# Two sets of transposes move from TensorE to transposing transfers, and the last tiles of a transformer layer are reordered

## The diff under test

The transposes of the probabilities of groups 1 to 3 and of all of `rc_tm` leave TensorE. SyncE issues each as a transposing transfer from SBUF to SBUF, one a tile, in its one queue between the stores and the loads; the copies out of PSUM on VectorE and ScalarE for these tiles are dropped. In the last group the v projection of tile 3 of the group stands behind the first two attention outputs. The last product of the last two tiles is issued by halves in the order tile 14 half 0, tile 15 half 0, tile 14 half 1, tile 15 half 1. VectorE takes the halves in the same order, and writes tile 14's output itself, ahead of the last tile's; ScalarE did that before. GpSimd's loads and additions are gated by other events.

```diff
-                    e.wait_ge(s_art, 4 * (g - 1) + s + 1)
...
             def attnout(g, s):
                 t = 4 * g + s
-                e.wait_ge(s_dpt, t // 2 + 1)
+                if g == 0:
+                    e.wait_ge(s_dpt, 1 if s == 0 else 2)
+                else:
+                    e.wait_ge(s_prT[s], 16 * g)
                 for j in (2 * s, 2 * s + 1):
                     got_v(e, g, j)
-                if s == 1:
-                    e.wait_ge(s_dpt, 2 * g + 2)
-                elif s > 1:
+                if s < 2:
+                    e.wait_ge(s_sub, 4 * g + 2 * s + 2)
...
-            def rc_transpose(g, s):
-                e.wait_ge(s_rc, 4 * g + s + 1)
-                e.wait_ge(s_dao, 2 * (4 * g + (2 if s < 2 else 3)) + 2)
-                bank = pb[4 + s].bitcast(BF16)
-                for c in range(NCH):
-                    mm = e.transpose(
-                        bank[:, c * 128:(c + 1) * 128],
-                        rcb[:, s * D + c * 128: s * D + (c + 1) * 128],
-                        ident[:, :])
-                mm.then_inc(s_pr, 1)
-            def ffn(g, s):
+            def ffn_unit(g, s, hf):
                 t = 4 * g + s
-                if t == 0:
+                if t == 0 and hf == 0:
                     e.wait_ge(s_sign, NCH)
-                e.wait_ge(s_art, t + 1)
-                for hf in range(2):
-                    j = 2 * s + hf
-                    free(j, g, got_f, got_o, g)
-                    if t == NT - 1 and hf == 1:
-                        for c, w, bank in ((512, 384, pb[3]), (896, 128, pb[4])):
-                            for kk in range(NCH):
-                                o = kk * D + c
-                                mm = e.matmul(
-                                    bank[:, 0:w],
-                                    rcf[:, s * D + kk * 128: s * D + (kk + 1) * 128],
-                                    swt[:, o:o + w],
-                                    start=(kk == 0), stop=(kk == NCH - 1))
-                            mm.then_inc(s_pf, 1)
-                        continue
+                if hf == 0:
+                    e.wait_ge(s_rcT[s], 16 * (g + 1))
+                j = 2 * s + hf
+                free(j, g, got_f, got_o, g)
+                if t == NT - 1 and hf == 1:
+                    parts = ((512, 384, pb[3]), (896, 128, pb[4]))
+                else:
+                    parts = ((hf * 512, 512, pb[j % 4]),)
...
                     q(g + 1, 0, 8)
-                    probs_transpose(g, 0)
-                    probs_transpose(g, 1)
-                    k(g + 1, 0, 2)
-                    probs_transpose(g, 2)
-                    probs_transpose(g, 3)
-                    k(g + 1, 2, 4)
+                    k(g + 1, 0, 4)
...
-                    probs_transpose(g, 0)
-                    probs_transpose(g, 1)
-                    v(g, 2)
-                    probs_transpose(g, 2)
-                    probs_transpose(g, 3)
-                    v(g, 3)
+                    for s in range(3):
+                        v(g, s)
                     attnout(g, 0)
                     attnout(g, 1)
+                    v(g, 3)
                     oproj(g, 0)
                     attnout(g, 2)
                     attnout(g, 3)
                     oproj(g, 1)
                 oproj(g, 2)
-                rc_transpose(g, 0)
                 oproj(g, 3)
-                rc_transpose(g, 1)
-                for s in range(4):
-                    ffn(g, s)
-                    if g == NG - 2 and s % 2 == 1:
+                if g == NG - 1:
+                    order = ((0, 0), (0, 1), (1, 0), (1, 1),
+                             (2, 0), (3, 0), (2, 1), (3, 1))
+                else:
+                    order = [(s, hf) for s in range(4) for hf in range(2)]
+                for s, hf in order:
+                    ffn_unit(g, s, hf)
+                    if g == NG - 2 and s % 2 == 1 and hf == 1:
                         scores(g + 1, s - 1)
                         scores(g + 1, s)
-                    if s < 2:
...
-            def resid2_last():
-                t = NT - 1
+            def resid2_last2():
+                t = NT - 2
                 sl = t % NX
                 e.wait_ge(s_sq1, t + 1)
-                for p, (c, w, bank) in enumerate(
-                        ((0, 512, pb[2]), (512, 384, pb[3]), (896, 128, pb[4]))):
-                    off = sl * D + c
-                    e.wait_ge(s_pf, 2 * t + p + 1)
+                def half(hf, bank, done):
+                    off = sl * D + hf * 512
+                    e.wait_ge(s_pf, done)
+                    e.scalar_tensor_tensor(
+                        xr[:, off:off + 512], bank[:, :],
+                        nm1[:, t:t + 1], xr[:, off:off + 512],
+                        op0=ALU.add, op1=ALU.add,
+                        accum_out=rs2[:, 2 * t + hf:2 * t + hf + 1]
+                    ).then_inc(s_z, 1)
+                def part(p, c, w, bank, done):
+                    off = (sl + 1) * D + c
+                    e.wait_ge(s_pf, done)
                     e.scalar_tensor_tensor(
                         xr[:, off:off + w], bank[:, 0:w],
-                        nm1[:, t:t + 1], xr[:, off:off + w],
+                        nm1[:, t + 1:t + 2], xr[:, off:off + w],
                         op0=ALU.add, op1=ALU.add).then_inc(s_z, 1)
-                    e.wait_ge(s_z, 2 * t + p + 1)
+                    e.wait_ge(s_z, done)
                     e.bn_stats(bns[:, 6 * p:6 * (p + 1)],
                                xr[:, off:off + w]).then_inc(s_bn, 1)
+                half(0, pb[0], 2 * t + 1)
+                e.wait_ge(s_sq1, t + 2)
+                part(0, 0, 512, pb[2], 2 * t + 2)
+                half(1, pb[1], 2 * t + 3)
+                e.wait_ge(s_z, 2 * t + 3)
+                e.tensor_scalar(
+                    nm2[:, t:t + 1], rs2[:, 2 * t:2 * t + 1],
+                    rs2[:, 2 * t + 1:2 * t + 2], -1.0 / D,
+                    op0=ALU.add, op1=ALU.mult).then_inc(s_nm2, 1)
+                part(1, 512, 384, pb[3], 2 * t + 4)
+                part(2, 896, 128, pb[4], 2 * t + 5)
...
                     resid2(t)
+                    resid2(t + 1)
                     out(t)
-                    resid2(t + 1)
-                    resid2(t + 2)
-                    resid2_last()
+                    resid2_last2()
+                    out(t + 2)
                     out_last()
...
+            def probs_transpose(t):
+                s = t % 4
+                e.wait_ge(s_prb, t + 1)
+                e.dma_start(
+                    bass.AP(prT, s * 512, [[4 * 512, 128], [128, 4], [1, 128]]),
+                    prb[:, s * 512:(s + 1) * 512].rearrange(
+                        "p (c f) -> p c f", c=4),
+                    transpose=True).then_inc(s_prT[s], 16)
+            def rc_transpose(t):
+                s = t % 4
+                e.wait_ge(s_rc, t + 1)
+                e.dma_start(
+                    bass.AP(rcf, s * D, [[4 * D, 128], [128, 8], [1, 128]]),
+                    rcb[:, s * D:(s + 1) * D].rearrange(
+                        "p (c f) -> p c f", c=8),
+                    transpose=True).then_inc(s_rcT[s], 16)
+            def store(t):
+                sl = t % NX
+                if t == NT - 3:
+                    e.wait_ge(s_aout, 1)
+                else:
+                    e.wait_ge(s_out, t + 1 if t < NT - 3 else t)
+                e.dma_start(y_h[t * 128:(t + 1) * 128, :],
+                            xr[:, sl * D:(sl + 1) * D]).then_inc(s_y[sl], 16)
+            for t in range(4):
+                rc_transpose(t)
             e.wait_ge(s_dq1, 8)
             for t in range(4, NX):
                 load_x(t)
-            for t in range(NT - 1):
-                sl = t % NX
-                if t < NT - 3:
-                    e.wait_ge(s_out, t + 1)
+            for g in range(NG):
+                t = 4 * g
+                if g == 0:
+                    for s in range(4):
+                        store(t + s)
+                    for s in range(4):
+                        probs_transpose(t + 4 + s)
+                elif g == 1:
+                    store(t)
+                    store(t + 1)
+                    probs_transpose(t + 4)
+                    probs_transpose(t + 5)
+                    store(t + 2)
+                    probs_transpose(t + 6)
+                    store(t + 3)
+                    probs_transpose(t + 7)
+                elif g == 2:
+                    store(t)
+                    probs_transpose(t + 4)
+                    probs_transpose(t + 5)
+                    store(t + 1)
+                    probs_transpose(t + 6)
+                    probs_transpose(t + 7)
+                    store(t + 2)
+                    store(t + 3)
                 else:
-                    e.wait_ge(s_aout, t - (NT - 3) + 1)
-                e.dma_start(y_h[t * 128:(t + 1) * 128, :],
```

(131 more changed lines are left out.)

## The program it belongs to

```python
q = (src @ Wq + bq).reshape(B, nb, bs, H, dk)      # bs = 64, H = 8, dk = 128
k = (src @ Wk + bk).reshape(B, nb, bs, H, dk)
v = (src @ Wv + bv).reshape(B, nb, bs, H, dk)
scores = jnp.einsum('bnqhd,bnkhd->bhnqk', q, k) * dk ** (-0.5)
probs = jax.nn.softmax(scores, axis=-1)
out = jnp.einsum('bhnqk,bnkhd->bnqhd', probs, v).reshape(B, S, D)
x = _layernorm(x + out @ Wo + bo)
x = _layernorm(x + jnp.einsum('bsi,oi->bso', x, jnp.sign(weight)))   # D = 1024
```

## Where the time went without the edit

| | |
|---|---|
| median of 3 runs | 323.42 us |
| the profiled execution | 323.78 us, its span 322.2 us |
| TensorE matmuls busy | 308.6 us (96%), 2024 instructions |
| VectorE busy | 185.8 us (58%) |
| ScalarE busy | 138.6 us (43%) |
| GpSimd busy | 58.3 us (18%) |
| chain of work that ended last | TensorE 83%, DMA 5%, VectorE 3%, ScalarE 3% |
| mean granted TensorE clock, core 0 | 0.996 of full speed |
| bytes moved by queue | q0 (GpSimd's) 16.78 MB, q1 14.96 MB |

### Profiler output for the unedited kernel

How to read it: one execution, slowest core, us unless ns; L and a number is a source line. 1 busy time by engine, 2 the same in 40 slices (tenths; PEclk the granted TensorE clock), 3 DMA queues, 4 the chain that set the end, 5 groups by cost and what they waited for, 6 DMA issues and landing times.

```text
span 322.2 us, 5942 instructions; the slowest of 8 cores (321.0 to 322.2 us)
## 1 busy us (share of the span) xinstructions
PE 308.6 (96%) x2024; PEld 147.9 (46%) x2024; DVE 185.8 (58%) x367; ACT 138.6 (43%) x240; POOL 58.3 (18%) x57
## 2 busy tenths in 40 slices
PE   6899999999999999999999999998999999989991
PEld 2344444445444454544444455544444554544541
DVE  0033529714899956684033655769346569858555
ACT  1022400014668475544333276445225656404674
POOL 7900000500062448025300000220320000000000
PEclk9999999999999999999999999999999999999998
DMA  4999999999996902964200001422500010220015
GB/s 27 157 146 135 142 177 163 183 168 237 220 170 119 249 3 75 142 205 167 67 2 0 0 2 54 144 65 77 187 2 0 2 49 19 102 95 1 3 65 195
DMA packets 9532, 32.37 MB, mean 100 GB/s; under 512 B 1184, under 2 KB 1184, under 8 KB 9120
## 3 DMA queue, kind: packets, MB, share of 16 engines
q0 software_dynamic: 5040, 16.78, 32.4%
q1 hardware_dynamic: 4320, 14.96, 14.4%
q10 hardware_dynamic: 144, 0.26, 0.2%
HBM read 38.29 MB, written 8.39 MB: 145 GB/s over the span
## 4 chain that ended last, share of the span: by engine, by line
PE 83%; DMA 5%; issue 3%; DVE 3%; ACT 3%; POOL 1%; DVEq 0%; ACTq 0%; POOLq 0%
PE pb L417 17%; PE pb L301 17%; PE pb L457 15%; PE pb L334 9%; PE pb L218 9%; PE pb L209 6%; DMA x_fm<-xt 5%; PE pb L291 4%; PE pb L430 2%; PE pb L394 2%; PE pb L357 1%; ACT sq_out L617 1%; PE pb L373 1%; DVE ssum L821 1%; POOL wv_sb L1116 1%
## 5 line engine op out<-in xcount | busy, mean ns | idle before, releaser
L1100 POOL TENSOR_TENSOR xr<-xr,bo_rows 128x1024 f32<-128x1024 f32 x16 | 38.9, 2444 | 119.1 <-DMA xr<-x 89.3
L417 PE MATMUL pb<-wo_sb,ao_sb 128*128 128x512 bf16 x256 | 56.9, 379 | 1.2 <-DVE ao_sb L847 1.2
L457 PE MATMUL pb<-swt_sb,rc_fm 128*128 128x512 bf16 x248 | 55.5, 379 | 0.0
L545 ACT ACTIVATE k_fm<-pb,bcol_sb 128x512 bf16<-128x512 f32 x28 | 18.9, 686 | 56.8 <-PE pb L291 32.9
L301 PE MATMUL pb<-x_fm,wk_sb 128*128 128x512 bf16 x192 | 43.1, 379 | 0.0
L417 PEld LDWEIGHTS pb<-wo_sb,ao_sb 128*128 128x128 bf16 x256 | 24.5, 98 | 29.6 <-issue 1.6
L457 PEld LDWEIGHTS pb<-swt_sb,rc_fm 128*128 128x128 bf16 x248 | 23.8, 98 | 26.4
L602 ACT ACTIVATE sq_out<-xr,negmean 128x1024 bf16<-128x1024 f32 x16 | 18.4, 1148 | 33.3 <-DVE rc_tm L873 33.3
L884 DVE SCALAR_TENSOR_TENSOR xr<-pb,negmean,xr 128x512 f32<-128x512 f32 x30 | 22.2, 750 | 14.9 <-PE pb L457 14.9
L847 DVE SCALAR_TENSOR_TENSOR ao_sb<-pb,bcol_sb 128x512 bf16<-128x512 f32 x32 | 19.8, 682 | 18.9 <-PE pb L394 18.9
L209 PE MATMUL pb<-wv_sb,x_fm 128*128 128x512 bf16 x128 | 28.4, 379 | 1.8 <-DMA wv_sb<-wv 1.2
(11 more groups left out here) (78 smaller groups left out, 312.0 us busy)
## 6 DMA issues: line engine op xcount, KB each, us to landing
y<-xr SPq DMA_DIRECT2D x15, 512.0 KB, 3.3
xr<-x SPq DMA_DIRECT2D x12, 512.0 KB, 4.6
x_fm<-xt POOLq DMA_DIRECT2D x8, 256.0 KB, 20.3
wv_sb<-wv POOLq DMA_DIRECT2D x8, 256.0 KB, 18.7
wq_sb<-wq POOLq DMA_DIRECT2D x4, 512.0 KB, 29.4
wk_sb<-wk POOLq DMA_DIRECT2D x4, 512.0 KB, 45.6
wo_sb<-wo POOLq DMA_DIRECT2D x1, 2048.0 KB, 63.4
xr<-x POOLq DMA_DIRECT2D x4, 512.0 KB, 26.3
```

What stands on the lines that cost most here:

```text
L417: mm = e.matmul(pb[j % 4][:, :], ao[:, s * D + kk * 128: s * D + (kk + 1) * 128], wo[:, kk * D + hf * 512: kk * D + (hf + 1) * 512], start ...
L457: mm = e.matmul(pb[j % 4][:, :], rcf[:, s * D + kk * 128: s * D + (kk + 1) * 128], swt[:, kk * D + hf * 512: kk * D + (hf + 1) * 512], sta ...
L545: e.activation(dst[:, j * GTOK:(j + 1) * GTOK], pb[j if g == 0 else j % 4][:, :], AF.Identity, bias=bcol[:, b0 + j:b0 + j + 1], scale=1.0) ...
L1100: e.tensor_tensor(xr[:, sl * D:(sl + 1) * D], xr[:, sl * D:(sl + 1) * D], bob[:, :], ALU.add).then_inc(s_xb, 1)
```

## Timing with the edit

The edit saved 2.7% of the run time.

The changed kernel took 314.47 us (median of 4 runs, 313.92 to 316.42) beside 323.50 us for the kernel before: a ratio of 0.973, 95% interval 0.969 to 0.977. Measured again later it took 312.00 us beside 323.01 us, ratio 0.967 (0.965 to 0.970). In the profiled execution (314.24 us) the median core's span is 310.7 us, before 321.4 us.

What follows compares the result with a forecast made beforehand. The prediction took TensorE, busy for 96% of the span, to bound the kernel wherever the change acts. It summed 323.4 - 12.1 + 0.3 = 311.6 us, said 311.8 for a small wait, range 310.3 to 315.5.

Steps and rivals of the forecast that it cites:

- Transposes, 22 groups at 0.45 us, 9.9 us: On TensorE: removing 16 residual groups and 12 half-size probability groups of transposes saves 22 times 0.45 us, 9.9 us.
- Two waits of TensorE that go with them: On TensorE: the 0.96 us wait for a probability tile and the last group's 1.23 us attention-output wait disappear.
- The transfers hide: Transposing transfers, estimated 3 to 4 us, fit group 1's first-tile slack of 8.2 us, plus 3.45 us per later tile.
- four tiles never queued up for 26 us: Slower case: serial transfers, 6.5 us a tile, make TensorE wait 7.4 us in four groups, about 341 us; slower chance 0.09.
- The end, 0.3 us longer: At the kernel's end: tile 14's ScalarE chain and VectorE output stand right ahead of the last tile's, adding 0.3 us.
- A small wait somewhere: At no named place: a small wait lifts the summed 311.6 us to the stated 311.8 us.

## Looking back

### Why the prediction was right, and where its number was short

The main cause of the measured 9.0 us (323.50 to 314.47 us) is that TensorE, which bounds the kernel nearly throughout, no longer runs 22 groups of eight transposes. With only the 16 residual groups put back on TensorE, unread, the typical core took 7.4 us more (317.2 against 309.8 us on one chip), 0.46 us a group; for the relief of ScalarE from their copies that leaves nothing. The other six groups, of the probabilities, were not put back, and rest on the same price in the rows. The Trainium skill, page "VectorE: DVE Perf Modes", section "The three transpose paths", gives 390 ns for a 128x128 block on TensorE and 1309 ns by DMA. Neither is the price here: eight blocks cost TensorE 450 ns, and by DMA eight took 3.1 us and four 2.4 us in the median, about 0.18 us a further block.

Point by point:

- **Transposes, 22 groups at 0.45 us, 9.9 us.** Right: 0.45 us in the rows, 0.46 us in the run with 16 of them put back.
- **Two waits of TensorE that go with them, 0.96 us for a tile of probabilities and 1.23 us for an attention output.** Both went. The second stood on every core. The first was read on the slowest core and taken for all: on the others it was 0.7 us or less, and absent on four. On core 0, the slowest before, the last matmul's end moved by the predicted 12.1 us (315.66 to 303.54); over the seven cores without a pause it moved by 11.3 us (means 314.57 and 303.27). Of these 0.8 us that wait makes 0.7.
- **The transfers hide: 3 to 4 us each against 8.2 us of slack and more.** Right for most, wrong for one. The median was 3.1 us, and four tiles never queued up for 26 us, which would have made 341 us. But the slack does not grow from tile to tile, as the prediction had it, because each later tile is also ready 3.4 to 3.9 us later. And the last residual tile of group 0 took 6.1 to 8.2 us, on all eight cores. On core 4 it took 8.2 us, and TensorE began that tile's product nearly 0.5 us late.
- **The end, 0.3 us longer.** Mis-sized: it grew by 0.55 us, from 6.76 to 7.31 us on the mean of the cores. The reason given was wrong as well. Tile 14's work ahead of the last tile's did not lengthen the chain (2.77 us from the last matmul to the last output, 2.92 before); what follows grew, from 3.84 to 4.54 us. With the old tail put back into the changed kernel the chain took 3.55 us and the typical core 0.4 us more, so the new order is right for the faster kernel.
- **"A small wait somewhere", 0.2 us.** This is the step that failed, and it hangs on the hiding. The slowest core fell further behind the typical one: by 1.9 to 4.15 us in the four measured runs, where the kernel before shows 0.35 to 1.25 us in 27 later runs. That is about half or more of the distance between the predicted 311.8 and the measured 314.47 us. The prediction took the time of a transfer from a plain store and did not look at what is moved around it: the loads of x for tiles 4 to 7 went from 103 to 117 us, and group 3's input from 127 to 117 us, so that they meet each other, the stores and the last residual tile of group 0. With group 3's input alone loaded some 30 us later, that tile took 3.1 to 3.8 us on every core, and the excess was at most 0.9 us in eight runs. That the early load slows the transfer is shown; that it makes the whole excess is likely and not shown. In the one trace that caught a lagging core (2.4 us between 124 and 132 us, core 4 alone) the late tile accounts for nearly 0.5 us. The rest stays open; the best hint is a 16 KB packet of the instruction queue, which came at 128.8 us on that core and between 112.6 and 116.2 us on the seven others.

Some luck was in it. In a later measurement, where the lag struck two runs of five, the kernel took 312.00 us, only 0.2 us from the prediction; but the kernel before was at 323.01 us there, 0.4 us below the value that the sum starts from. And the late load took away the lag but not time from the median: 312.10 us beside 312.00.

### What to carry to other kernels

Where TensorE is busy nearly throughout, price what leaves it by the difference of starts around it, and take the whole of it as gained once the replacement's longest latency, not its median, is smaller than the slack of each tile in its stage: here 3.1 us was the median and 8.2 us the longest, against about 8 us. Read a wait that you count as gained on all cores, not on the slowest alone. When a change moves large loads in the schedule, look at what they now meet, and measure the distance of the slowest core to the median one: a gain on the typical core is worth only as much as the slowest core keeps of it. Where the profile names no releaser for a pause, look up by hand when the transfers landed that the engine waits for in the program.

### What the runs showed of the hardware

- A transposing transfer from SBUF to SBUF landed in 3.1 us for 128x1024 bf16 and 2.4 us for 128x512 (medians), issued between stores and loads in the same queue; a plain 256 KB store near the end took 2.3 to 2.8 us before and 2.6 to 3.7 us in the changed kernel. The 28 of them brought 5.77 MB in 23,424 packets, some 246 bytes each, and raised that queue's share of the DMA engines from 14.4% to 24.1%.
- The same 128x1024 transfer took 5.6 to 8.2 us on 32 profiled cores where GpSimd issued a 2 MB load about half a microsecond behind it, and 3.1 to 3.8 us on 16 cores where that load was moved away.
- TensorE of a single core paused for 1.64 us between matmuls with no releaser that the profile names, while SyncE's queue alone held 97% of the DMA engines; on another core it held 95%, and TensorE did not pause. On the core that paused, a packet of the instruction queue came some 12 us later than on any other.
